# Experts' first weights fetched for each tile and held stationary, in a routed two-layer transformer kernel

## What was changed

In the first product the weights become the stationary operand, in blocks of 128 by 128, and the turned rows are moved past them, 128 columns at a time, so the hidden units come out on the partitions. The turns of the hidden values and their copies out of PSUM are gone. Layer 0's w1 and w3 are interleaved in blocks of 128 units, and its sixth chunk of hidden units is filled up with zeros to 128. The first weights of a tile's expert are fetched for that tile into one of two buffers, also where the expert is the same as the tile before; the fetch for tile i+1 waits for the first product of tile i-1. Only the second weights stay in SBUF for the whole layer. The first fetch of a layer, and the row fetches of layer 1, no longer wait for the last residual of attention.

```diff
-W13 = 2 * KC * F0
-W2 = K0 * D
-U1 = KC * F1
-U2 = K1 * D
-WE = W13 + W2
-UE = U1 + U2
-ARENA = E0 * WE
+N1 = [2 * F0 // P, K1]
+GROUPS = [3, 2]
+FW = [KC * n * P for n in N1]
+SW = [K0 * D, K1 * D]
+SECOND = max(E0 * SW[0], E1 * SW[1])
 KBLK = NB * H * C
...
@@ -335,14 +347,27 @@
             sp.dma_start(fb[:], fbias).then_inc(s["route_in"], 16)
             def experts(L, lo, hi):
-                n, first = (WE, UE)[L], (W13, U1)[L]
+                n = SW[L]
                 for e in range(lo, hi):
-                    sp.dma_start(arena[:, e * n:e * n + first], (w13, u1)[L][e]).then_inc(s[f"w_in{L}_{e}"], 16)
-                    sp.dma_start(arena[:, e * n + first:(e + 1) * n], (w2, u2)[L][e]).then_inc(s[f"w_in{L}_{e}"], 16)
+                    sp.dma_start(arena[:, e * n:(e + 1) * n], (w2, u2)[L][e]).then_inc(s[f"w_in{L}_{e}"], 16)
             experts(0, 0, EARLY[0])
             def ffn(L):
+                def first_weights(i, u):
+                    if not isinstance(i, int) or i >= 2:
+                        sp.wait_ge(s["g1_mm"], gth(L, i - 2, GROUPS[L] - 1))
+                    e = 0 if isinstance(i, int) and i == 0 else (
+                        sp.value_load(tab[L][0:1, 0, bass.ds(i, 1)], min_val=0, max_val=EXP[L] - 1))
+                    sp.dma_start(fw[:, u, 0:FW[L]], (w13, u1)[L][bass.ds(e, 1)].rearrange("a p n -> (a p) n")
+                                 ).then_inc(s[f"fw_in{u}"], 16)
+                sp.wait_ge(s["st_mm"], ME * NU * (L + 1))
+                first_weights(0, 0)
+                sp.wait_ge(s["pv_mm"], 2 * NU * (L + 1))
+                experts(L, EARLY[L], EXP[L])
                 if L == 0:
                     sp.wait_ge(s["pad_done"], 16 * (E0 + E1))
@@ -363,11 +388,10 @@
                 def step(i, u, prev, nxt):
                     if nxt:
                         load(i + 1, 1 - u)
-                    if isinstance(i, int) and EARLY[L] + i < EXP[L]:
-                        experts(L, EARLY[L] + i, EARLY[L] + i + 1)
+                        first_weights(i + 1, 1 - u)
                     if L == 1 and isinstance(i, int) and i == ALONE - 1:
+                        sp.wait_ge(s["resid"], 2 * NT)
                         sp.dma_start(out[:, TB:NT, :], X[:, TB:NT, :]).then_inc(s["stored"], 16)
                 expert_tiles(sp, L, step)
...
@@ -857,9 +880,14 @@
                     t.matmul(bD[:, 0:E0], ones[:], cum[:, NT], start=True, stop=True).then_inc(s["cnt_mm"], 1)
             def ffn(L):
-                E, width, nk = EXP[L], (F0, F1)[L], (K0, K1)[L]
-                base = (WE, UE)[L]
-                second_at = (W13, U1)[L]
+                E, nk = EXP[L], (K0, K1)[L]
+                def hidden(i):
+                    if L == 0:
+                        pe.wait_ge(s["hided"], hth(i))
+                    else:
+                        pe.wait_ge(s["acted"], gth(L, i, GROUPS[L] - 1))
                 def turn_x(i, u):
                     pe.wait_ge(s[f"xt_in{u}"], dma_th(L, i, u))
@@ -870,54 +898,28 @@
                         m = transpose(mX[:, k * P:(k + 1) * P], xt[:, u, k * P:(k + 1) * P])
                     m.then_inc(s["xtT_mm"], 1)
-                def first(i, u, e, half):
-                    if half == 0:
-                        pe.wait_ge(s["xtT_cp"], mth(L, i))
-                    if L == 0:
-                        if later(i):
-                            pe.wait_ge(s["hided"], 2 * i - 1 + half)
-                        for w in range(2):
-                            for k in range(KC):
-                                m = t.matmul(mG[2 * half + w][:, 0:HALF0], xtT[:, u, k, :],
-                                             arena[:, bass.ds(e * base + (w * KC + k) * F0 + half * HALF0, HALF0)],
-                                             start=k == 0, stop=k == KC - 1)
-                    else:
-                        if not isinstance(i, int) or i >= 2:
-                            pe.wait_ge(s["acted"], 2 * MT[0] + 2 * i - 3 + half)
+                def first(i, u):
+                    pe.wait_ge(s[f"fw_in{u}"], dma_th(L, i, u))
+                    pe.wait_ge(s["xtT_cp"], mth(L, i))
+                    if not isinstance(i, int) or i >= 2:
+                        hidden(i - 2)
+                    w = fw[:, u, 0:FW[L]].rearrange("p (k n) -> p k n", k=KC)
+                    for n in range(N1[L]):
+                        dst = mG[3 * u + n // 4][:, n % 4 * P:(n % 4 + 1) * P]
                         for k in range(KC):
-                            m = t.matmul(mG[2 * u + half][:], xtT[:, u, k, :],
-                                         arena[:, bass.ds(e * base + k * F1 + half * 512, 512)],
-                                         start=k == 0, stop=k == KC - 1)
-                    m.then_inc(s["g1_mm"], 1)
-                def turn_h(i):
-                    if L == 0:
-                        pe.wait_ge(s["hided"], 2 * i + 2)
-                    else:
-                        pe.wait_ge(s["acted"], 2 * MT[0] + 2 * i + 2)
-                    for g in range(2):
-                        if later(mth(L, i, 2, g) - 2):
-                            pe.wait_ge(s["hidT_cp"], mth(L, i, 2, g) - 2)
-                        for c in range(4 * g, min(4 * g + 4, nk)):
-                            n = min(P, width - c * P)
-                            m = transpose(mT[g][0:n, (c - 4 * g) * P:(c - 4 * g + 1) * P], hid[:, c * P:c * P + n])
-                        m.then_inc(s["hidT_mm"], 1)
-                def second(i, e):
+                            m = t.matmul(dst, w[:, k, n * P:(n + 1) * P], xtT[:, u, k, :], start=k == 0, stop=k == KC - 1)
+                        if n % 4 == 3 or n == N1[L] - 1:
+                            m.then_inc(s["g1_mm"], 1)
+                def second(i, u, e):
+                    hidden(i)
                     if later(mth(L, i) - 1):
                         pe.wait_ge(s["yt_cp"], mth(L, i) - 1)
                     for c in range(nk):
-                        if c % 4 == 0:
-                            pe.wait_ge(s["hidT_cp"], mth(L, i, 2, c // 4))
-                        n = min(P, width - c * P)
-                        m = t.matmul(mY[:, 0:D], hidT[0:n, c * P:(c + 1) * P],
-                                     arena[0:n, bass.ds(e * base + second_at + c * D, D)],
-                                     start=c == 0, stop=c == nk - 1)
+                        m = t.matmul(mY[:, 0:D], hidT[:, u, c * P:(c + 1) * P],
+                                     arena[:, bass.ds(e * SW[L] + c * D, D)], start=c == 0, stop=c == nk - 1)
                     m.then_inc(s["y2_mm"], 1)
                 def expert(i):
@@ -936,21 +938,15 @@
                 def step(i, u, prev, nxt):
                     if nxt:
                         turn_x(i + 1, 1 - u)
-                    e = expert(i)
-                    if isinstance(i, int) and i < E:
-                        pe.wait_ge(s[f"w_in{L}_{i}"], 32)
-                    first(i, u, e, 0)
+                    first(i, u)
                     if prev:
-                        turn_h(i - 1)
-                    first(i, u, e, 1)
-                    if prev:
-                        second(i - 1, expert(i - 1))
+                        if isinstance(i, int) and i <= E:
+                            pe.wait_ge(s[f"w_in{L}_{i - 1}"], 16)
+                        second(i - 1, 1 - u, expert(i - 1))
                 expert_tiles(pe, L, step)
-                turn_h(MT[L] - 1)
...
@@ -1138,35 +1134,27 @@
                 def turned(i, u):
                     ac.wait_ge(s["xtT_mm"], mth(L, i))
-                    if later(mth(L, i, 2, 1) - 4):
-                        ac.wait_ge(s["g1_mm"], mth(L, i, 2, 1) - 4)
+                    if not isinstance(i, int) or i >= 2:
+                        ac.wait_ge(s["g1_mm"], gth(L, i - 2, GROUPS[L] - 1))
                     a.copy(xtT[:, u].rearrange("p k n -> p (k n)"), mX[:, 0:D]).then_inc(s["xtT_cp"], 1)
                 def activate(i, u):
-                    for half in range(2):
-                        ac.wait_ge(s["g1_mm"], mth(L, i, 2, half))
-                        if later(mth(L, i, 2, half) - 2):
-                            ac.wait_ge(s["hidT_mm"], mth(L, i, 2, half) - 2)
-                        if L == 0:
-                            m = a.activation(hid[:, half * HALF0:(half + 1) * HALF0], mG[2 * half][:, 0:HALF0], ACT.Silu)
-                        else:
-                            m = a.activation(hid[:, half * 512:(half + 1) * 512], mG[2 * u + half][:], ACT.Gelu)
-                        m.then_inc(s["acted"], 1)
-                def hidden_out(i):
-                    for g in range(2):
-                        ac.wait_ge(s["hidT_mm"], mth(L, i, 2, g))
-                        if later(mth(L, i) - 1):
-                            ac.wait_ge(s["y2_mm"], mth(L, i) - 1)
-                        if L == 0 and g == 1:
-                            a.copy(hidT[:, 4 * P:5 * P], mT[1][:, 0:P])
```

(110 more changed lines are left out.)

## The program it belongs to

```python
# layer 0, for every token and its two chosen experts e, weighted by cw
h = silu(x @ w1[e].T) * (x @ w3[e].T)      # w1, w3: 704 x 256
out = out + cw[:, e:e + 1] * (h @ w2[e].T) # w2: 256 x 704
# layer 1, tokens sorted by expert
h = gelu(xs @ w1[e])                       # w1: 256 x 1024
ys = h @ w2[e]                             # w2: 1024 x 256
out = zeros.at[tok].add(ys * weight) + bias
```

## Baseline

| what | value |
|---|---|
| time, median of 3 runs | 1062.81 us (1056.95 to 1064.16) |
| the profiled execution | 1060.58 us, span 1058.9 us |
| TensorE matmul busy (PE) | 918.1 us, 87% of the span |
| TensorE weight load busy (PEld) | 641.4 us, 61% |
| ScalarE busy (ACT) | 411.9 us, 39% |
| VectorE busy (DVE) | 353.8 us, 33% |
| PE busy, stretch 300 to 500 us (layer 0's tiles) | 200.00 of 200.00 us, granted clock 1.00 |
| PE busy, stretch 880 to 1000 us (layer 1's tiles) | 120.00 of 120.00 us, granted clock 1.00 |
| DMA in those two stretches | 31 and 42 GB/s |
| DMA at 240 to 300 us, slices of 1.5 us | up to 458 GB/s |
| first weights of one expert, issue to landing | 1408 KB in 10.3 us (layer 0), 1024 KB in 8.2 us (layer 1, each half of its weights) |

### One profiled run, no edit

The page is one execution under the profiler, slowest core; times in us unless marked ns, Lnnn a source line. Parts: engine busy times, 40 slices in busy tenths (PEclk is TensorE's granted clock), DMA queues, the critical chain, the costliest instruction groups (busy, mean ns, idle before and its releaser), DMA issues. The chain is left out here.

```text
span 1058.9 us, 16772 instructions
## 1 busy us (share of the span) xinstructions
PE 918.1 (87%) x5358; PEld 641.4 (61%) x5359; DVE 353.8 (33%) x1021; ACT 411.9 (39%) x874; POOL 196.9 (19%) x270
## 2 busy tenths in 40 slices
PE   6689999848999999999999754997889699999980
PEld 3467777625666667666766433765665366766750
DVE  5366765452111111111111427676663000000002
ACT  2467776612222222222222241775665333333320
POOL 3121223230000000000000533233440000000015
PEclk9599999978999999999999756898999899999995
DMA  9400001019401011000020323011100371101003
GB/s 311 183 1 2 21 21 41 27 54 375 196 30 30 30 32 37 30 30 30 30 89 15 110 100 119 20 32 35 46 30 2 126 317 66 45 30 40 25 20 119
DMA packets 27130, 76.76 MB, mean 72 GB/s; under 512 B 5216, under 2 KB 16608, under 8 KB 23360
## 3 DMA queue, kind: packets, MB, share of 16 engines
q1 hardware_dynamic: 19440, 55.14, 14.1%
q0 software_dynamic: 7632, 20.85, 5.7%
HBM read 57.10 MB, written 18.87 MB: 72 GB/s over the span
## 5 line engine op out<-in xcount | busy, mean ns | idle before, releaser
L883 PE MATMUL bank<-arena,xtT 128*128 (+1 forms) x640 | 204.6, 463 | 0.0
L918 PE MATMUL bank<-arena,hidT 128*128 (+2 forms) x848 | 201.3, 384 | 1.1 <-ACT hidT L1168 1.1
L918 PEld LDWEIGHTS bank<-arena,hidT 128*128 128x128 f32 (+1 forms) x848 | 157.5, 189 | 50.2 <-issue 25.4
L883 PEld LDWEIGHTS bank<-arena,xtT 128*128 128x128 f32 x640 | 116.6, 192 | 52.4 <-issue 2.1
L546 POOL DMA_DIRECT2D ffn<-xy x63 | 34.2, 542 | 554.8 <-DVE xy L1551 554.8
L680 PE MATMUL bank<-fast 96*128 96x308 f32 x256 | 93.7, 380 | 35.2 <-DVE nmax L1353 34.0
L1353 DVE TENSOR_REDUCE nmax<-bank 128x2 f32<-128x308 f32 x224 | 102.5, 471 | 59.8 <-PE bank L680 58.5
L1551 DVE COPY xy<-bank 128x256 f32<-128x256 f32 x63 | 26.8, 425 | 258.8 <-PE bank L918 258.8
L1543 DVE TENSOR_TENSOR hid<-hid,bank 128x352 f32<-128x352 f32 x80 | 41.7, 522 | 209.9 <-ACT hid L1152 209.8
L1168 ACT COPY hidT<-bank 128x512 f32<-128x512 f32 x86 | 48.2, 588 | 144.0 <-PE bank L574 144.0
L1143 ACT COPY xtT<-bank 128x256 f32<-128x256 f32 x63 | 23.5, 372 | 185.5 <-PE bank L574 185.5
(11 more groups left out here) (178 smaller groups left out, 1084.7 us busy)
## 6 DMA issues: line engine op xcount, KB each, us to landing
arena<-in_u SPq DMA_DIRECT2D x16, 1024.0 KB, 8.2
arena<-in_w SPq DMA_DIRECT2D x9, 1408.0 KB, 10.3
xy<-rows SPq DMA_DIRECT2D x63, 128.0 KB, 2.1
ffn<-xy POOLq DMA_DIRECT2D x63, 128.0 KB, 2.4
arena<-in_w SPq DMA_DIRECT2D x9, 768.0 KB, 11.0
rows<-xtT SPq DMA_DIRECT2D x17, 128.0 KB, 4.5
pack<-in_pack SPq DMA_DIRECT2D x2, 1024.0 KB, 5.3
X<-in_x SPq DMA_DIRECT2D x1, 1792.0 KB, 7.9
```

The costliest lines, as they stand in the source:

```text
L883: m = t.matmul(mG[2 * half + w][:, 0:HALF0], xtT[:, u, k, :], arena[:, bass.ds(e * base + (w * KC + k) * F0 + half * HALF0, HALF0)], start ...
L918: m = t.matmul(mY[:, 0:D], hidT[0:n, c * P:(c + 1) * P], arena[0:n, bass.ds(e * base + second_at + c * D, D)], start=c == 0, stop=c == nk - 1)
```

## Expected

TensorE's matmuls were taken to bound the kernel; 22 us from layer 0's tiles, 13 us from layer 1's and most of a 3.47 us wait summed to about 38 us saved, giving 1022 us, range 992 to 1060.

## Timing with the edit

Faster: a run takes 4.0% less time than it did.

The changed kernel takes 1018.91 us (median of 4 runs, 1018.32 to 1021.45) where the kernel before, in the runs beside it, takes 1062.54 us: ratio 0.9603, 95% interval 0.9564 to 0.9642, 44 us faster.

The account below looks back on a forecast made before the run.

Parts of the forecast that it names:

- ScalarE's copies would give nothing: Tile loops: the copies of hidden values by ScalarE that go were hidden already, so removing them does not count.
- The 0.3 us of the second product laid on the 64-row chunk: Layer 0's second product: 0.24 us a matmul against layer 1's 0.214; the 0.3 us loss falls there and padding removes it.
- The pace of a load and its matmul (a pair) with 128 columns: First product, the open term: 0.117 us a pair, saving 0.55 us a tile, 22 us in layer 0 and 13 in layer 1.
- The strongest way to slower: First product: each pair takes the load's 0.19 us, 2496 pairs cost 182 us more, about 1206 us; chance of slower 0.16.
- layer 1's wait for rows would mostly go: Start of layer 1: most of the 3.47 us wait for rows goes.
- the fetches would not slow the tiles: Weight fetches: some 1.4 MB per 8 us, 180 GB/s, with over a tile's time to land; little waiting expected.
- more if loads hide wholly: Addition to the sum of about 38 us: the saving is larger if weight loads hide wholly; no size given.

## Looking back

### Why the prediction was right, and which terms were mis-sized

- **The main cause is that TensorE, which has no idle time in the tile loops, got less to do.** The turns of the hidden values are gone (0.65 us a tile in layer 0, 0.87 us in layer 1), and the 64-row chunk, whose row count held up weight loads, is padded. With the turns alone put back, the changed kernel took 1062.0 us, ratio 1.0005 to the kernel before: they are worth 43 us. With the padding alone the kernel before fell from 1060.44 to 1046.48 us, 14 us. Against these stand two losses: the first product became 0.17 us longer in each of 40 tiles of layer 0 and 0.13 us in each of 23 of layer 1, 10 us, and the waits for rows at the starts of the two layers grew by 3.6 and 2.8 us, 6 us. 43 + 14 - 10 - 6 = 41 us, of 44 measured.
- **That ScalarE's copies would give nothing: right.** 45 us less ScalarE work (411.9 to 366.4 us) bought no time that can be seen: with the turns put back and the copies still gone, the kernel lost 43 us, and the turns' own time is 46 us.
- **The 0.3 us of the second product laid on the 64-row chunk: right, and shown.** It measured 0.29 us, with 0.06 us more in the turn behind it. The Trainium skill ("TensorE: Matmul & The Clock Gate", section "Step-by-step: what each phase is for") says that loads are pulled ahead of running matmuls when the row groups do not conflict or the load goes to the background buffer. That the padding removed 40 waits before loads does not speak against it; which of the two conditions failed before, no run here shows.
- **The pace of a load and its matmul (a pair) with 128 columns: mis-sized.** The prediction took 0.117 us, from loads in attention that precede 256 columns; it measured 0.1116 us. That is (0.117 - 0.1116) * 2496 = 13 us of the forecast that were too cautious. That model was of another type: the kernel declares those operands of attention float32r, and there 256 columns pass in 0.12 us, where the float32 second product of layer 1 takes 0.216 us a pair for 256 columns (3.45 us for 16); whether load or columns set the 0.12 us is not shown. In the changed kernel it is the load: with only 64 columns a pair still took 0.1105 us, while float32r pairs in attention whose loads have 32 columns start every 0.055 us. The Trainium skill ("TensorE: Matmul & The Clock Gate", section "LDWEIGHTS (loading the stationary operand)") gives columns / 1.2 ns for a load, by which 107 ns is an estimate for 128 columns. The measured pace at the upper clock level is about 4% above it.
- **The strongest way to slower, each pair taking the load's recorded 0.19 us: it did not happen.** The load's duration in the records (0.19 us) is not its spacing: the 44 loads of a tile start every 0.11 us and overlap.
- **That layer 1's wait for rows would mostly go: wrong.** It rose from 3.47 to 6.26 us. The row fetch was issued 0.8 us before the last output product (809.58 and 810.40 us), and no longer after it, but three second weights of 1 MB had been issued just ahead of it, from 807.40 us on, in the same queue. That the wait at layer 0's start grows as well (10.38 to 13.94 us) the prediction did not see: there the weights delay the landing of the scattered rows. With the second weights that are still to come fetched behind the first row fetches, the waits were 11.00 us in layer 0 and none for the fetch in layer 1, and the kernel took 1011.84 us. In that run's profile only layer 1 gained (4.5 us): in layer 0 the third tile's rows then came late instead (2.07 us), and the granted clock fell to its lower level once more. The Trainium skill ("DMA: Bandwidth & Descriptors", section "Queues, rings and completion order") states that each DMA engine takes the descriptors of a ring in order; layer 1's rows, 8.2 us from issue to first use where it was 2.3 us before, agree.
- **That the fetches would not slow the tiles: right, behind the starts of the layers.** HBM reads doubled from 57 to 118 MB, and from 300 to 500 us DMA moves 220 GB/s where it was 31, yet TensorE's matmuls are busy for all of it. The first weights land in 6.1 us within a period of 7.7 us.

The two errors have opposite signs: in the profiled executions the tiles gained 52 us where 35 were forecast, and the waits at the starts of the layers lost 6 us where about 3 were to be gained. The terms add up to about 1025 us; the forecast went 3 us lower, with only "more if loads hide wholly" as a reason. That the time then came out 3 us from the forecast of 1022 us is in part luck; the mechanism, TensorE's own time, was right.

### What to carry to other kernels

Where a product's result must be turned before the next product, make the weights stationary, so that the result comes out turned; with tiles of 128 rows, as here, the moved columns are the same in number, and TensorE saves the turns. Price the new form by the spacing of neighbouring loads, not by the recorded duration of one, and pad the last chunk to the row count of the others. When weights are fetched for each tile, put the fetches that are not needed at once behind the small ones that the first tiles wait for, and look at the tile after: in layer 1 this gained 4.5 us, in layer 0 it moved the wait to the third tile's rows and gained nothing.

### What the runs showed of the hardware

- A float32 load of 128x128 with 64 columns behind it keeps 0.1105 us at full clock and 0.211 us at the lower level; with 128 columns it is 0.1116 us. Here fewer columns than 128 bought nothing.
- With half the columns the granted clock stayed at its lower level longer at the start of a layer (0.50 from 240 to 260 us and 0.89 to 300 us, against 0.66 and 1.00), although loads and matmuls are shown busy without a gap. The run with less arithmetic was the slower one, 1032.98 (one run) against 1018.91 us: its first two tiles of each layer, at the lower level, took 15 us longer, and its later tiles as long as before. Why the clock stayed low is not shown.
- A chunk of 64 rows among chunks of 128 cost 0.35 us each time, and with it filled up to 128 rows the kernel before took 14 us less.
